# A graph transformer's first experts stage: inverse roots moved from GpSimd to VectorE, shares and second bias placed inside their pair

## The chip, the core and the metric

One core of a Trainium2 chip runs the whole program as one launch. The metric is the device time in microseconds (us), start to end. TensorE multiplies matrices and transposes, VectorE and ScalarE do element work, GpSimd does small element work and issues indirect DMAs, SyncE issues plain DMAs. The engines run their own instruction streams and meet at semaphores.

## The reference, cut to what matters

Two layers over 12500 nodes of 256 features. Each layer adds a graph convolution over 212500 edges and a linear attention to the nodes, and then a feed-forward part. The stage of this case ends the first layer:

```python
x = x + gcn_residual(xn) + mix(xn)        # two layer norms of its own: gcn's h, the mixer's output
tokens = layernorm(x)
logits = tokens @ router_w.T; probs = softmax(logits); top 2 of 8, shares sum to 1
out = tokens
for e in range(8):
    out = out + combine[:, e:e+1] * (gelu(tokens @ w1[e] + b1[e]) @ w2[e] + b2[e])
x = x + out
xn = layernorm(x)                         # goes to the second layer
```

So each node needs four inverse standard deviations here: of the convolution's output (H), of the mixer's output (MIX), of the sum before the experts (X1) and of the result (X2).

## The kernel before, in words

Nodes lie in 100 tiles of 125 rows; the stage (`finish_layer0`) works on pairs of tiles, 50 in all. It is a software pipeline: step i runs the experts ("moe") of pair i, the front of pair f = i + 1 (convolution, query, mixer, tokens, router, shares) and the back of pair b = i - 1 (next layer's normalized rows, keys, context). Every engine runs the same 32 slots a step, written out by hand in order; a hardware loop covers two steps, 24 times, and steps 0, 49 and the lone front before them and the lone back after them stand outside the loop. Step 49 has no front.

In each slot TensorE computes one first product (`up`) or one second product (`down`) of an expert, and the other work is dealt out among the slots. All fp32: a matmul is two records in the profile. `ps_up` and `ps_dn` have two buffers each; `ps_T` (transposes) and `ps_M` (the other products) have one each, so their users wait for each other in the written order.

What matters around the change:

- VectorE: `expert_sum(e, j)` (L1544) adds an expert's product to `acc`; TensorE's next `down` into this buffer waits for it (`dn_kept`). `statistics` (L1525, L1529) gives means and variances. `add_b2` (L1551) adds the shares times the second bias in slots 1 and 2, before the first expert's sum. `gcn_residual` in slot 13 has 5 operations a tile, `mixer_residual` in slot 20 has 3, `tokens` (L1658) stands in slot 23, router and shares (L1670 to L1706) in slots 27 and 28.
- GpSimd: `rstd` (L1457, L1460) makes each inverse root: add epsilon, then power -0.5, on 125x2 values. Between the roots it issues the step's 34 indirect DMAs (L1475), scatters of 128 records of 12 bytes each that sort the edges for the next layer. The cuts:

```python
shares = [0, RPP // 4, RPP * 5 // 12, RPP // 2, RPP]   # RPP = 34: 8, 6, 3 and 17 scatters
```

  The order is root X2, 8 scatters, root H, 6, root MIX, 3, root X1, 17. After a step's scatters are in the queue it raises `share_done`.
- SyncE: per step it loads x for the front (after the last reader of the old x, in gcn_residual), then the step's records and places (after `share_done`), and then it stores the back's rows.
- ScalarE: gelu (L1771), the copies of transposes and products out of PSUM, the exponentials; `keep_gates` (L1834) copies the turned shares in slots 30 and 31.
- TensorE: `turn_gates` (L2018) transposes the shares of pair f in slots 30 and 31, `second_bias` (L1915) multiplies them with the second bias in slots 0 and 1 of the next step; its second call waits for the first `add_b2`. `turn_tokens` stands in slots 24 and 25, `router` in 26 and 27.

Of the kernel before, what the change touches and what calls it, by code (L numbers as in the profile page):

```python
# [17 lines left out]
I32 = mybir.dt.int32  # L18
U32 = mybir.dt.uint32
BF16 = mybir.dt.bfloat16  # L20
ALU = mybir.AluOpType
# [1261 lines left out]
def finish_layer0(nc, k):  # L1283
# [11 lines left out]
    with ExitStack() as ctx:  # L1295
# [13 lines left out]
        neg_half = sb("neg_half", [P, TE])  # L1309
# [27 lines left out]
        rs = sb("rstds", [P, 4, TE])  # L1337
        rec = sb("rec", [LANES, 2, RPP, 3], I32)
# [7 lines left out]
        LN_X2, LN_H, LN_MIX, LN_X1 = range(4)  # L1346

# [8 lines left out]
        names = ("setup", "power_ready", "k_below", "k_exp", "share_done", "setup_mm", "consts", "x_free", "xs_ready",  # L1356
# [6 lines left out]
        (S.setup, S.power_ready, S.k_below, S.k_exp, S.share_done, S.setup_mm, S.consts, S.x_free, S.xs_ready,  # L1363
# [27 lines left out]
        def _(eng):  # L1391
# [24 lines left out]
            def run(i, n, turn, front=True, moe=True, back=True):  # L1416
                f, b = (i + 1 if moe else i), i - 1
                if front:
                    for j in range(TE):
                        if moe:  # L1420

                            eng.wait_ge(S.h_chain, f * 10 - 1 + j)
                        eng.dma_start(x[:, j, :], k.x[bass.ds(f * (P * TE) + j * P, P), :]).then_inc(x_in[j], 16)
# [20 lines left out]
        def _(eng):  # L1444
# [4 lines left out]
            eng.memset(neg_half[:], -0.5).then_inc(S.power_ready, 1)  # L1449
            eng.wait_ge(S.power_ready, 1)  # L1450
            eng.sem_inc(S.share_done, 1)

            def rstd(which, pair):

                eng.wait_ge(mv_ready[which], pair + 1)
                eng.nop(nofuse=True)
                eng.tensor_scalar(ve[:, which, :], mv[:, which, :, 1], LN_EPS, None, ALU.add).then_inc(rs_steps[which], 1)  # L1457
                eng.wait_ge(rs_steps[which], pair + 1)
                eng.nop(nofuse=True)
                eng.tensor_tensor(rs[:, which, :], ve[:, which, :], neg_half[:], ALU.pow).then_inc(rs_ready[which], 1)  # L1460

            def run(i, n, turn, front=True, moe=True, back=True):
                f, b = (i + 1 if moe else i), i - 1


                shares = [0, RPP // 4, RPP * 5 // 12, RPP // 2, RPP]

                def scatter(part):
                    if not moe:
                        return  # L1470
                    if part == 0:
                        eng.wait_ge(rec_in[n], turn * 32 + 32)
                        eng.nop(nofuse=True)
                    for r in range(shares[part], shares[part + 1]):
                        eng.indirect_dma_start(  # L1475
                            out=k.sorted_recs, out_offset=bass.IndirectOffsetOnAxis(ap=pos[:, n, r:r + 1], axis=0),
                            in_=rec[:, n, r, :], in_offset=None).then_inc(scattered[n], 16)
# [12 lines left out]
                scatter(3)  # L1490
                if moe and (not isinstance(i, int) or i > 0):
# [10 lines left out]
        def _(eng):  # L1502
# [28 lines left out]

            def run(i, n, turn, front=True, moe=True, back=True):
# [3 lines left out]
                def expert_sum(e, j):  # L1536
# [3 lines left out]
                    if e == 0:  # L1540
                        eng.wait_ge(S.acc_ready, i * TE + j + 1)
# [29 lines left out]
                def x_and_sums(j):  # L1571
                    t = f * TE + j
                    eng.wait_ge(x_in[j], f * 16 + 16)
                    if moe:
                        eng.wait_ge(S.h_chain, f * 10 - 1 + j)
# [34 lines left out]

                def gcn_residual():
# [1605 lines left out]
```

## Time and profile before

| | us |
|---|---|
| three runs | 11634.07, 11706.56, 11658.92 |
| median | 11658.92 |
| the profiled execution's own time | 11664.39 |
| its span in the profile | 11662.8 |
| TensorE busy in the span | 7992.8 (69%) |
| VectorE busy | 5967.6 (51%) |
| ScalarE busy | 1699.6 (15%) |
| GpSimd busy | 5827.4 (50%) |

In the profile PE is TensorE, PEld its weight load, DVE VectorE, ACT ScalarE, POOL GpSimd and SP SyncE. A group's row gives line, engine, operation, the tiles it writes and reads, count, busy time, mean duration, and the idle time just before it with what ended it. "Remote" is a signal whose giver the profile doesn't find, "issue" is idle time in which it sees no wait. Starts of matmuls are recorded, their ends are modelled. PEclk is the granted clock of TensorE as a share of 2.4 GHz.

### The profile page before, as it was taken

The page shows a single profiled execution, that of the slowest core. Times are in us where ns is not written, and L with a number is a line of the kernel's source. Part 1 is how long each engine was busy: PE and PEld are TensorE (multiplying, and loading weights), DVE is VectorE, ACT ScalarE, POOL GpSimd, SP SyncE. Part 2 cuts the span into 40 slices and gives each one's busy share as a digit, 9 for nine tenths or more (in the row PEclk, how much of TensorE's full clock was granted, in tenths as well). Part 3 has the DMA queues.
Part 4 walks back from the last instruction along what each step waited for, and adds up shares of the span by engine and source line. Part 5 has one row for each costly group of instructions (what it writes and reads, how often), then busy time and mean ns, then how long its engine had stood idle before and what let it go on. Part 6 is the DMA issues. An engine that isn't in the chain of part 4 may idle for free. (4 is left out here: it accounts for less than half of the span.)

```text
span 11662.8 us, 138544 instructions
## 1 busy us (share of the span) xinstructions
PE 7992.8 (69%) x34023; PEld 5782.8 (50%) x34023; DVE 5967.6 (51%) x19421; ACT 1699.6 (15%) x3225; POOL 5827.4 (50%) x6435
## 2 busy tenths in 40 slices
PE   4826666666666677776777776577777777777779
PEld 3614444444444455555555555355545554544547
DVE  5736665566666444444444444355455455555762
ACT  0000000000000233333333333000000000001210
POOL 2235555555555455555555555556555565551002
PEclk7657777777777788888888888688888887888989
DMA  1042222222222100000000000222222222222335
GB/s 46 28 114 83 84 83 84 81 86 84 84 84 82 31 14 13 13 13 13 13 14 13 13 13 12 61 82 89 84 85 85 83 88 85 84 84 77 94 84 166
DMA packets 464053, 737.22 MB, mean 63 GB/s; under 512 B 145169, under 2 KB 317487, under 8 KB 463067
## 3 DMA queue, kind: packets, MB, share of 16 engines
q0 software_dynamic: 235408, 493.09, 14.9%
q1 hardware_dynamic: 214944, 224.70, 6.8%
q10 hardware_dynamic: 13240, 15.44, 0.5%
q14 instruction: 435, 3.56, 0.1%
q8 instruction: 26, 0.43, 0.0%
HBM read 624.32 MB, written 108.50 MB: 63 GB/s over the span
## 5 line engine op out<-in xcount | busy, mean ns | idle before, releaser
L894 POOL DMA_INDIRECT sum_gathered<-table,sum_idx x3600 | 3491.9, 970 | 2385.7 <-PE sum_agg_res L959 1174.8
L959 PE MATMUL sum_agg_res<-sum_gathered,sum_lay 125*125 125x256 f32 x7200 | 2486.7, 487 | 1178.1 <-DVE sum_lay L925 403.7
L959 PEld LDWEIGHTS sum_agg_res<-sum_gathered,sum_lay 125*125 125x125 f32 x7200 | 1573.8, 235 | 1842.0 <-DVE all_sums L944 958.3
L944 DVE TENSOR_TENSOR all_sums<-all_sums,sum_agg_res 125x256 f32 x3600 | 1510.5, 420 | 1641.7 <-PE sum_agg_res L959 805.8
L1475 POOL DMA_INDIRECT sorted_recs<-fin_rec,fin_pos x1700 | 1709.4, 1006 | 497.6 <-issue 497.3
L925 DVE TENSOR_SCALAR sum_lay<-all_lane,sum_dloc_now,sum_w_now 125x125 f32<-125x125 f32 x3612 | 1268.3, 351 | 21.5 <-DVE sum_xn_tiles L1076 9.7
L1544 DVE SCALAR_TENSOR_TENSOR fin_acc<-fin_ps_dn,fin_comb,fin_acc 125x256 f32<-125x256 f32 x800 | 385.4, 482 | 1537.0 <-PE fin_ps_dn L1904 717.0
L1896 PE MATMUL fin_ps_up<-fin_tokens_T,fin_w 128*128 128x250 f32 x3200 | 976.1, 441 | 15.4 <-issue 9.2
L1904 PE MATMUL fin_ps_dn<-fin_w,fin_hidden 128*125 128x256 f32 x3200 | 844.6, 397 | 108.0 <-issue 67.1
L1896 PEld LDWEIGHTS fin_ps_up<-fin_tokens_T,fin_w 128*128 128x128 f32 x3200 | 678.6, 225 | 182.9 <-issue 86.6
L1904 PEld LDWEIGHTS fin_ps_dn<-fin_w,fin_hidden 128*125 128x125 f32 x3200 | 590.8, 194 | 223.7 <-issue 148.1
L1457 POOL TENSOR_SCALAR fin_var_eps<-fin_mean_var 125x2 f32<-125x2 f32 x200 | 44.3, 221 | 1122.3 <-DVE fin_mean_var L1529 1112.6
L1771 ACT ACTIVATE fin_hidden<-fin_ps_up,fin_b 128x250 f32<-128x250 f32 x800 | 375.3, 470 | 1045.9 <-PE fin_ps_up L1896 873.2
L2416 PE MATMUL sum_ps_C<-sum_x_T,sum_w 128*128 128x500 f32 x800 | 400.7, 625 | 145.6 <-ACT sum_x_T L2343 143.0
L1059 DVE CUSTOM_DVE_ANT_0 sum_junk<-sum_src_hot,sum_ps_rank 125x100 f32<-125x100 bf16 x1700 | 335.6, 253 | 175.6 <-DMA plan_w_g<-in_edge_weight,plan_row_i 163.6
L2425 PE MATMUL sum_ps_A<-sum_w,sum_low 128*125 128x256 f32 x1600 | 392.8, 390 | 35.4 <-ACT sum_low L2348 33.9
L1135 PE MATMUL sum_ps_rank<-sum_src_hot,sum_edges_after 125*125 125x100 bf16 x1700 | 209.2, 257 | 273.1 <-DVE sum_rank_now L1059 221.9
L2425 PEld LDWEIGHTS sum_ps_A<-sum_w,sum_low 128*125 128x125 f32 x1600 | 307.1, 193 | 163.8 <-issue 76.8
L1049 DVE TENSOR_TENSOR sum_src_hot<-sum_lane,steps_src_tile 125x400 bf16<-125x400 bf16 x425 | 243.4, 573 | 267.1 <-DMA plan_w_g<-in_edge_weight,plan_row_i 183.7
L1135 PEld LDWEIGHTS sum_ps_rank<-sum_src_hot,sum_edges_after 125*125 125x125 bf16 x1700 | 192.2, 172 | 378.5 <-DVE sum_rank_now L1059 274.2
L1915 PE MATMUL fin_ps_M<-fin_b,fin_comb_T 8*125 8x256 f32 x200 | 120.5, 703 | 292.4 <-DVE fin_acc L1551 278.0
L2673 POOL TENSOR_SCALAR slices_var_eps<-slices_mean_var 125x2 f32<-125x2 f32 x50 | 11.0, 219 | 615.9 <-DVE slices_mean_var L2716 603.8
(483 smaller groups left out, 10941.7 us busy)
## 6 DMA issues: line engine op xcount, KB each, us to landing
sum_gathered<-table,sum_idx POOLq DMA_INDIRECT x3600
sorted_recs<-fin_rec,fin_pos POOLq DMA_INDIRECT x1700
slice_weights<-slices_sw SPq DMA_DIRECT2D x50, 480.0 KB
out_sw<-slice_weights SPq DMA_DIRECT2D x50, 480.0 KB
deg_x_tiles<-in_x SPq DMA_DIRECT2D x100, 125.0 KB
sum_x_tiles<-in_x SPq DMA_DIRECT2D x100, 125.0 KB
fin_x<-in_x SPq DMA_DIRECT2D x100, 125.0 KB
x<-fin_acc SPq DMA_DIRECT2D x100, 125.0 KB
```

Source lines behind the costliest of these rows:

```text
L894: eng.indirect_dma_start(out=self.rows[:, s % self.RING, :], out_offset=None, in_=self.table, in_offset=bass.IndirectOffsetOnAxis(ap=self. ...
L925: ins = eng.tensor_scalar(self.lay[:, g % 2, l, :], k.lane[0:P, 0:P], self.dl[:, s:s + 1], self.wl[:, s:s + 1], ALU.is_equal, ALU.mult)
L944: eng.tensor_tensor(sums, sums, res, ALU.add).then_inc(self.added, 1)
L959: eng.matmul(self.res[s % self.RES][:, 0, :], self.lay[:, g % 2, l, :], self.rows[0:P, s % self.RING, :], start=True, stop=True).then_inc( ...
L1135: mm = eng.matmul(ps_rank[:, q, :], upper[:], hot[:, slot(b), q, :], start=False, stop=False, skip_group_check=True)
L1475: eng.indirect_dma_start(out=k.sorted_recs, out_offset=bass.IndirectOffsetOnAxis(ap=pos[:, n, r:r + 1], axis=0), in_=rec[:, n, r, :], in_o ...
L1544: eng.scalar_tensor_tensor(out=acc[:, n, j, :], in0=ps_dn[j][:, :], scalar=comb[:, n, j, e:e + 1], in1=acc[:, n, j, :], op0=ALU.mult, op1= ...
L1771: eng.activation(hid[:, e % 2, c, :], ps_up[c][:, :], ACT.Gelu, bias=b1[:, c, e:e + 1])\
L1896: mm = eng.matmul(ps_up[c][:, :], w1[:, e, m, c * H2:(c + 1) * H2], xtT[:, n, m, :, :], start=(m == 0), stop=(m == 1))
L1904: mm = eng.matmul(ps_dn[j][:, :], hid[:, e % 2, m, j * P:(j + 1) * P], w2[:, e, m, :], start=(m == 0), stop=(m == 1))
L2416: mm = eng.matmul(ps_C[u % 2][:, 0:T], w1[:, m, u * 128:(u + 1) * 128], xT[:, m, :], start=(m == 0), stop=(m == 1))
L2425: mm = eng.matmul(ps_A[j // 2][0:P, (j % 2) * D:(j % 2 + 1) * D], hid[:, u % 2, j * P:(j + 1) * P], w2[:, u, :], start=(u == 0 and j % 2 = ...
```

## The change

1. GpSimd makes no inverse roots any more. It waits for the records and issues the 34 scatters of a step in one go.
2. VectorE makes the four roots: epsilon added, a first guess by integer arithmetic on the bits, three Newton steps, 12 operations on 125x2 in all, cut into three pieces of four that lie in different slots (X2 in slots 0 to 2, H in 8 to 10, MIX in 17 to 19, X1 in 20 to 22).
3. For H and MIX gamma is joined with the subtraction of the mean in one operation, which needs no root (`gcn_scale` in slot 10, `mixer_scale` in slot 18). The root is applied together with beta (H) or with the addition to `acc` (MIX). This is one operation less a tile in each.
4. The transposes of the shares move from the end of the step before to slots 19 and 20 of their own pair, the bias products to slots 21 and 23, their additions to slots 22 and 24, behind the sum of expert 4. Tokens' transposes and router move back one slot, the router's and shares' work on VectorE is spread over slots 28 to 31. Waits on `ps_T` and `ps_M` follow the new order.

```diff
 GpSimd, run:
-                if back:
-                    rstd(LN_X2, b)
-                scatter(0)
-                if front:
-                    rstd(LN_H, f)
-                scatter(1)
-                if front:
-                    rstd(LN_MIX, f)
-                scatter(2)
-                if front:
-                    rstd(LN_X1, f)
-                scatter(3)
+                eng.wait_ge(rec_in[n], turn * 32 + 32)
+                eng.nop(nofuse=True)
+                for r in range(RPP):
+                    eng.indirect_dma_start(
+                        out=k.sorted_recs, out_offset=bass.IndirectOffsetOnAxis(ap=pos[:, n, r:r + 1], axis=0),
+                        in_=rec[:, n, r, :], in_offset=None).then_inc(scattered[n], 16)
 VectorE:
+            def inverse_root(which, pair, first, last):
+
+                v, y, r = ve[:, which, :], root[:, which, :], rs[:, which, :]
+                for step in range(first, last):
+                    if step == 0:
+                        eng.wait_ge(mv_ready[which], pair + 1)
+                        eng.nop(nofuse=True)
+                        ins = eng.tensor_scalar(v, mv[:, which, :, 1], LN_EPS, None, ALU.add)
+                    else:
+                        eng.wait_ge(rs_steps[which], pair * 11 + step)
+                        if step == 1:
+                            ins = eng.tensor_scalar(y.bitcast(I32), v.bitcast(I32), 1, None, ALU.logical_shift_right)
+                        elif step == 2:
+                            ins = eng.tensor_scalar(r.bitcast(I32), y.bitcast(I32), -1.0, ROOT_SEED, ALU.mult, ALU.add)
+                        elif step % 3 == 0:
+                            ins = eng.scalar_tensor_tensor(out=y, in0=r, scalar=-0.5, in1=r, op0=ALU.mult, op1=ALU.mult)
+                        elif step % 3 == 1:
+                            ins = eng.tensor_tensor(y, y, v, ALU.mult)
+                        else:
+                            ins = eng.scalar_tensor_tensor(out=r, in0=y, scalar=1.5, in1=r, op0=ALU.add, op1=ALU.mult)
+                    ins.then_inc(rs_ready[which] if step == 11 else rs_steps[which], 1)
...
+                def gcn_scale():
+                    eng.wait_ge(mv_ready[LN_H], f + 1)
+                    eng.nop(nofuse=True)
+                    for j in range(TE):
+                        eng.scalar_tensor_tensor(out=h[:, j, :], in0=h[:, j, :], scalar=mv[:, LN_H, j, 0:1],
+                                                 in1=half_gamma[:], op0=ALU.subtract, op1=ALU.mult)\
+                           .then_inc(S.h_chain, 1)
...
                 def add_b2(j):
 
                     eng.wait_ge(S.b2_done, i * TE + j + 1)
-                    eng.wait_ge(S.xt_added, i * TE + j + 1)
+                    eng.wait_ge(S.dn_kept, i * 16 + B2_AFTER * 2 + j + 3)
...
-                        if slot == 1 or slot == 2:
-                            add_b2(slot - 1)
+                        if slot == 22 or slot == 24:
+                            add_b2(slot // 2 - 11)
...
+                        if slot < 3:
+                            inverse_root(LN_X2, b, slot * 4, slot * 4 + 4)
...
+                        if 8 <= slot < 11:
+                            inverse_root(LN_H, f, slot * 4 - 32, slot * 4 - 28)
...
 TensorE:
-                        if slot < 2:
-                            second_bias(slot)
+                        if slot == 19 or slot == 20:
+                            turn_gates(slot - 19)
+                        elif slot == 21 or slot == 23:
+                            second_bias(slot // 2 - 10)
...
-                        elif slot == 24 or slot == 25:
-                            turn_tokens(slot - 24)
-                        elif slot == 26 or slot == 27:
-                            router(slot - 26)
-                        elif slot == 30 or slot == 31:
-                            turn_gates(slot - 30)
+                        elif slot == 25 or slot == 26:
+                            turn_tokens(slot - 25)
+                        elif slot == 27 or slot == 28:
+                            router(slot - 27)
```

## Rows read from the trace of the kernel before

**Rows 1.** The page, its head line: span and instructions
```profile
span 11662.8 us, 138544 instructions
```

**Rows 2.** Windows: columns, then one 700 us stretch of the stage
```profile
core 0: us, PE busy (x) PEld busy (x) DVE busy (x) ACT busy (x) POOL busy (x), PEclk, DMA share, GB/s
...
4600.00:5300.00 700.00, 502.45 (x2065) 380.91 (x2064) 289.95 (x933) 222.89 (x430) 379.28 (x420) 0.82 0.06 13
```

**Rows 3.** The tile of means: duration ns, first and last start
```profile
L1658 DVE TENSOR_SCALAR fin_tokens<-fin_acc,fin_mean_var,fin_rstds x100: 405/410/415, 3867.8 to 7262.9; 125x256 f32<-125x256 f32 x100
```

**Rows 4.** Waits of 4600 to 5300 us: total us, times, longest us
```profile
PE fin_ps_M L1915 <- DVE fin_acc L1551: 57.4, 9, 8.8
...
PE fin_ps_T L1951 <- DVE fin_tokens L1658: 19.5, 10, 2.0
...
DVE fin_acc L1544 <- remote: 136.0, 25, 8.8
```

**Rows 5.** Timeline from 5030 us: start, us, instruction, idle before, releaser
```profile
5030.75 1.18 POOL L1475 DMA_INDIRECT sorted_recs<-fin_rec,fin_pos  x1 [0.20 <-issue]
...
5034.96 1.97 PE L1904 MATMUL fin_ps_dn<-fin_w,fin_hidden 128*125 128x256 f32 x8
...
5037.17 1.10 PE L1904 MATMUL fin_ps_dn<-fin_w,fin_hidden 128*125 128x256 f32 x4 [0.23 <-issue]
...
5040.91 0.48 DVE L1544 SCALAR_TENSOR_TENSOR fin_acc<-fin_ps_dn,fin_comb,fin_acc 125x256 f32<-125x256 f32 x1 [1.95 <-remote]
...
5049.40 0.48 DVE L1544 SCALAR_TENSOR_TENSOR fin_acc<-fin_ps_dn,fin_comb,fin_acc 125x256 f32<-125x256 f32 x1 [8.01 <-remote]
...
5051.18 0.96 POOL L1475 DMA_INDIRECT sorted_recs<-fin_rec,fin_pos  x1 [0.30 <-issue]
...
5055.04 0.48 DVE L1544 SCALAR_TENSOR_TENSOR fin_acc<-fin_ps_dn,fin_comb,fin_acc 125x256 f32<-125x256 f32 x1 [5.16 <-remote]
```

**Rows 6.** Last pair: GpSimd's lines from 7289.3 to 7332.1, then timeline
```profile
L1475 POOL DMA_INDIRECT sorted_recs<-fin_rec,fin_pos x34 | 32.7, 961 | 10.3 <-issue 10.3
...
7304.99 0.48 DVE L1544 SCALAR_TENSOR_TENSOR fin_acc<-fin_ps_dn,fin_comb,fin_acc 125x256 f32<-125x256 f32 x1 [4.47 <-remote]
...
7325.41 2.07 PE L1931 MATMUL fin_ps_M<-fin_w_k,fin_next_norm_T 128*125 128x256 f32 x4 [20.42 <-issue]
...
7337.43 0.48 DVE L1544 SCALAR_TENSOR_TENSOR fin_acc<-fin_ps_dn,fin_comb,fin_acc 125x256 f32<-125x256 f32 x1 [31.95 <-remote]
```

**Rows 7.** Windows: three stretches with late TensorE signals
```profile
5037.15:5055.10 17.95, 6.95 (x16) 3.64 (x16) 2.74 (x16) 0.28 (x2) 11.49 (x12) 0.60 0.04 5
...
5110.00:5126.50 16.50, 4.80 (x12) 2.43 (x12) 2.77 (x8) 0.51 (x2) 10.84 (x13) 0.57 0.04 6
...
7299.30:7337.40 38.10, 13.69 (x39) 8.70 (x38) 0.97 (x2) 2.36 (x7) 24.89 (x26) 0.64 0.02 2
```

**Rows 8.** Windows: three stretches in which the work flows
```profile
5062.10:5109.20 47.10, 43.26 (x193) 34.58 (x192) 23.77 (x77) 19.94 (x39) 24.96 (x28) 0.94 0.07 17
...
5128.60:5180.00 51.40, 44.50 (x195) 35.42 (x195) 24.98 (x82) 20.07 (x39) 27.32 (x30) 0.93 0.07 17
...
5072.70:5100.60 27.90, 27.48 (x124) 21.72 (x124) 16.37 (x49) 14.27 (x28) 11.77 (x13) 1.00 0.04 10
```

**Rows 9.** Windows: from one fall of TensorE's clock to its next rise
```profile
5040.56:5067.87 27.31, 12.42 (x29) 8.11 (x30) 5.74 (x15) 3.77 (x7) 15.33 (x18) 0.50 0.06 13
```

**Rows 10.** Lines of 3900 to 7300 us on VectorE, two sizes
```profile
L1695 DVE TENSOR_TENSOR fin_gate<-fin_gate 125x2 f32<-125x2 f32 x49 | 8.0, 164 | 1.7
...
L1647 DVE TENSOR_TENSOR fin_mix<-fin_mix,fin_mix_gamma 125x256 f32<-125x256 f32 x98 | 36.9, 418 | 0.0
```

**Rows 11.** Timeline of SyncE's queue: loads of x and records
```profile
5091.88 0.76 SPq L1423 DMA_DIRECT2D fin_x<-in_x  x2
...
5109.24 0.26 SPq L1430 DMA_DIRECT2D fin_rec<-rec_d  x1
```

**Rows 12.** GpSimd's scatter line by itself: duration min/median/max in ns
```profile
L1475 POOL DMA_INDIRECT sorted_recs<-fin_rec,fin_pos x1700: 954/958/3363, 3868.0 to 7331.1; - x189
```

More of the change, by code:

```diff
@@ L1337, in finish_layer0 @@
         rs = sb("rstds", [P, 4, TE])
+        root = sb("roots", [P, 4, TE])
         rec = sb("rec", [LANES, 2, RPP, 3], I32)
@@ L1346, in finish_layer0 @@
         LN_X2, LN_H, LN_MIX, LN_X1 = range(4)
+        ROOT_SEED = 1597463007.0
+        B2_AFTER = 4
         w_in = sem("w_in")
@@ L1448, in _, with run @@
                          channel_multiplier=1).then_inc(spare_lanes, 1)
-            eng.memset(neg_half[:], -0.5).then_inc(S.power_ready, 1)
-            eng.wait_ge(S.power_ready, 1)
             eng.sem_inc(S.share_done, 1)
-            def rstd(which, pair):
-                eng.wait_ge(mv_ready[which], pair + 1)
+            def run(i, n, turn, front=True, moe=True, back=True):
+                if not moe:
+                    return
+                eng.wait_ge(rec_in[n], turn * 32 + 32)
@@ L1456, in rstd @@
                 eng.nop(nofuse=True)
[L1457 to L1477, printed above, removed]
-                if back:
-                    rstd(LN_X2, b)
-                scatter(0)
-                if front:
-                    rstd(LN_H, f)
-                scatter(1)
-                if front:
-                    rstd(LN_MIX, f)
-                scatter(2)
-                if front:
-                    rstd(LN_X1, f)
-                scatter(3)
-                if moe and (not isinstance(i, int) or i > 0):
@@ L1734, in run @@
                             query_softmax(slot - 8)
+                        elif slot == 10:
+                            gcn_scale()
                         elif slot == 13:
@@ L1840, in run @@
                             gelu(e, c)
+                        if slot == 20 or slot == 21:
+                            keep_gates(slot - 20)
                     if front:
@@ L1908, in second_bias @@
                 def second_bias(j):
-                    if j == 0:
-                        eng.wait_ge(S.r_kept, i * TE + TE)
+                    if j == 1:
+                        eng.wait_ge(S.acc_ready, i * TE + 1)
+                    elif front:
+                        eng.wait_ge(S.mix_kept, f * TE + TE)
                     else:
-                        eng.wait_ge(S.acc_ready, i * TE + 1)
+                        eng.wait_ge(S.k_kept, b * TE + TE)
                     eng.wait_ge(S.cT_kept, i * TE + j + 1)
@@ L2005, in turn_tokens @@
                 def turn_tokens(j):
-                    eng.wait_ge(S.xT_kept if j else S.qT_kept, f * TE + (1 if j else TE))
+                    if j == 1:
+                        eng.wait_ge(S.xT_kept, f * TE + 1)
+                    elif moe:
+                        eng.wait_ge(S.cT_kept, i * TE + TE)
+                    else:
+                        eng.wait_ge(S.qT_kept, f * TE + TE)
                     eng.wait_ge(S.xt_ready, f * TE + j + 1)
@@ L2010, in router @@
                 def router(j):
-                    eng.wait_ge(S.r_kept if j else S.mix_kept, f * TE + (1 if j else TE))
+                    if j == 1:
+                        eng.wait_ge(S.r_kept, f * TE + 1)
+                    elif moe:
+                        eng.wait_ge(S.acc_ready, i * TE + TE)
+                    else:
+                        eng.wait_ge(S.mix_kept, f * TE + TE)
                     eng.wait_ge(S.xT_kept, f * TE + j + 1)
```

106 lines of the change are left out of this document (58 added, 48 removed).

## Prediction, made before the changed kernel ran

> **What bounds the kernel now.** I read the page first, then windows over the stage that the diff touches, then the waits of one even stretch, and last the timeline of single pairs. The span is 11662.8 us [rows 1]. Only the first layer's experts stage is edited. Its fronts (one a pair of tiles) start their token step from 3867.8 to 7262.9 us [rows 3]: 49 intervals, so a pair takes 3395.1 / 49 = 69.3 us. In 700 us of it TensorE is busy 502, VectorE 290, GpSimd 379 [rows 2]. No engine is full. The 2065 matmul records in 700 us are 2065 / 700 x 69.3 = 204 a pair. Where the work flows best, 124 of them take 27.9 us at the full clock of 2.4 GHz, 4.44 a microsecond [rows 8]; at that rate a pair would be 46 us. So 23 us of each pair are lost, and the reader should ask where.
>
> The waits name part of it. In ten pairs TensorE idles 57.4 us for the first bias addition (L1551) and 19.5 us for the tokens (L1658) [rows 4]. But VectorE's expert sums (L1544) also wait 136.0 us on "remote", a signal whose giver the profile doesn't find, and that is the clue. In the timeline of one pair [rows 5] GpSimd starts a run of scatters (L1475) at 5030.75. TensorE's second-product matmuls are done, by their modelled ends, at 5036.93 and 5038.27 us; the sums that need nothing else start at 5040.91 and 5049.40. The last sum starts at 5055.04, about 3 us after the last of 17 scatters (5051.18 + 0.96). So while GpSimd issues scatters one behind the other, TensorE's completions reach the others late, after the first five or so scatters; when the run is over all is prompt again. In the 17.95 and 16.5 us of two such stretches TensorE issues 16 and 12 matmuls [rows 7], 0.9 and 0.7 a microsecond. I call such a stretch "held".
>
> The last pair of the stage is the test within this trace. It has no front, so GpSimd takes no roots between, and its 34 scatters stand in one row [rows 6]. There the held stretch lasts from 7299.3 to 7337.4, 38.1 us with 39 matmuls, 1.0 a microsecond [rows 7]: one sum starts at 7304.99, the next at 7337.43, after 31.95 us of idleness on "remote", and one TensorE product has 20.42 us of idleness before it [rows 6]. The clock goes with it: the mean grant is 0.64 in that stretch [rows 7], and in a normal pair it is at 0.50 (1.2 GHz) for 27.3 us, rising only after work has flowed again [rows 9].
>
> **The change part by part.**
>
> 1. *GpSimd loses its four roots.* It now waits once for the records and then issues all 34 scatters without a break. Today the four roots cut them into 8, 6, 3 and 17. A scatter takes 0.96 us and the idle time before it 10.3 / 34 = 0.30 [rows 6], so the run is 34 x 1.26 = 42.8 us. GpSimd itself has room: 42.8 of at least 69 us. When does it start? SyncE loads x when gcn_residual has finished with it (5091.88) and the records next, today at 5109.24, when GpSimd has released its share [rows 11]. After the change GpSimd's queue is far ahead, so the record load follows the x load at once, and the run starts a few us after slot 13 of every pair. It never waits for anything after that, so it is unbroken.
>
> The held stretch of a pair thus becomes the last pair's: 38.1 us with 39 matmuls, in place of today's. The other 204 - 39 = 165 matmuls flow. Their rate comes from the long flowing stretches, 193 in 47.1 us and 195 in 51.4 us [rows 8]; both contain the wait for tokens, 19.5 / 10 = 2.0 us [rows 4], which the change removes (part 2): 193 / 45.1 = 4.28 and 195 / 49.4 = 3.95, mean 4.11. They start with TensorE at half clock, so the recovery is in them. New pair: 38.1 + 165 / 4.11 = 38.1 + 40.1 = 78.2 us, which is 8.9 above 69.3. The first pair's and the last pair's work is not in that: 48 pairs have the new run, 48 x 8.9 = +427 us.
>
> Bounds. Low: held 3 us less with 36 matmuls, the rest at the best rate: 35.1 + 168 / 4.44 = 72.9, +173 us. High: the whole run of 42.8 us held, at the lowest rate of [rows 7], 12 / 16.5 = 0.73 (31 matmuls), the rest at 3.95: 42.8 + 173 / 3.95 = 86.6, +830 us. I take the middle, since it is a measured run of the same 34 scatters in the same pipeline.
>
> 2. *Roots on VectorE.* 48 operations on 125x2 come in. Such an operation is 164 ns [rows 10], and with the pipeline's gap I take 0.2 us: 9.6 us a pair. Joining gamma to the mean and the reciprocal deviation to the residual takes away four operations of 418 ns [rows 10], 1.7 us. VectorE's load goes from 290 / 700 x 69.3 = 28.7 to about 37 us a pair, under half of the new pair. The pieces of four, 0.8 us, lie in slots in which VectorE waits for TensorE, so I cost them at nothing; without that cover twelve pieces would be 9.6 us a pair. The removed wait of the tokens is booked in part 1.
>
> 3. *Shares turned and second bias inside the pair.* The transposes leave slots 30 and 31 for 19 and 20, the bias products slots 0 and 1 for 21 and 23, the additions slots 1 and 2 for 22 and 24. This removes TensorE's wait for L1551, 5.7 us a pair [rows 4]. It is not in the flowing stretches of [rows 8], so it is not counted again; today it stands at the end of the held stretch. The number of products is the same. In their new place they are handshakes within the new run, and each costs a late signal. The new waits (the additions for the sum of expert 4, the router for the additions) have work of two slots behind them: nothing, against a late signal of up to 10 us that the high bound has.
>
> A rule speaks against part 2 as well. The scatters take 958 ns in the median and up to 3363 [rows 12]. If half of the 48 new VectorE operations fell into the run and each held a scatter for its own 164 ns, the run would be 3.9 us longer and the pair 3.9 x (1 - 1 / 4.11) = 3.0 us, +142 us. The Trainium skill, "SBUF — State Buffer", section "SBUF: two separate sides", says that a VectorE operation in a two-port mode locks GpSimd out, so that it can't write the descriptors of its DMAs. No row tells whether a 125x2 operation does that; by the rule it would be the +142, by the row's median nothing. I take nothing.
>
> **Rivals.**
>
> *A, faster: the held time doesn't grow with the run.* Then the last pair's 31.95 us have another cause, such as leaving the loop and running instructions for the first time, and a pair has one held stretch as today, (17.95 + 16.5) / 2 = 17.2 us with 14 matmuls: 17.2 + 190 / 4.11 = 63.4 us, -5.9 x 48 = -283, 11376 us. For it: only one long run is in the trace. Against: within a run of 17 the sums come later and later, and the late ones end with the run, not before [rows 5]. It decides where the held stretch x satisfies x + (204 - x) / 4.11 = 69.3: under 26 us the change pays. Chance 0.17.
>
> *B, within 1%:* the held stretch grows to 23 to 29 us only, because the signals come oftener than in the last pair. 1% is 117 us or 2.4 us a pair. 11660 us, chance 0.11.
>
> *C, VectorE's pieces add to the rest:* each of the twelve holds up an expert sum, 9.6 us more a pair: 87.8, 12550 us. Against: VectorE idles 410 of 700 us [rows 2]. Chance 0.05.
>
> *Forecast:* the run of 34 holds each pair as it holds the last one. Chance 0.67.
>
> **The numbers.** Against its own span the profiled execution would be 11662.8 + 427 = 12090 us. Its own time of 11664.4 us is 5.5 us above the median of the three runs, 11658.9. So I predict 11658.9 + 427 = 12086 us. The forecast's own range is 11830 (+173) to 12490 (+830). The range that is to hold 8 in 10 leaves out A and takes in B: 11600 to 12490. About 1% is what a measurement of this kernel can tell from no change. Faster 0.17 (A), same 0.11 (B), slower 0.72 (the forecast and C).
>
> **What would show it.** Right: 34 scatters in a row in each pair at 1.26 us; VectorE's expert sums waiting on "remote" for 10 us and more; TensorE's granted clock in the stage below today's 0.82, near 0.7; a pair of 78 us; GpSimd's busy time down, TensorE's waits for L1551 and L1658 gone. Wrong: long runs with prompt sums (A), or pairs in which TensorE waits for a sum that stands behind a root on VectorE (C). The most doubtful step is that one pair at the stage's end stands for 48 in the loop.

## The result, and the profile after

| | before | after |
|---|---|---|
| median of 8 runs each, same chip, us | 11672.79 | 12531.27 |
| range, us | 11634.07 to 11706.56 | 12499.84 to 12553.86 |
| ratio after / before | | 1.0735, 95% interval 1.0715 to 1.0754 |
| span of the profiled execution, us | 11662.8 | 12542.5 |

The change costs 858 us, 7.4%. The prediction had the sign and +427 us; its range ended at 12490, 41 us short.

The page of after: the head line, the busy line, the granted clock in 40 slices, and three groups (busy us, mean ns, idle before and its releasers).

```profile
span 12542.5 us, 141279 instructions
...
PE 8039.2 (64%) x34023; PEld 5822.0 (46%) x34023; DVE 6299.5 (50%) x21621; ACT 1686.8 (13%) x3225; POOL 5567.5 (44%) x6034
...
PEclk7657777777777777777877787768888888888989
...
L1459 POOL DMA_INDIRECT sorted_recs<-fin_rec,fin_pos x1700 | 1642.9, 966 | 2754.5 <-DMA fin_pos<-pos_d 2251.4
...
L1539 DVE SCALAR_TENSOR_TENSOR fin_acc<-fin_ps_dn,fin_comb,fin_acc 125x256 f32<-125x256 f32 x800 | 386.3, 483 | 2119.6 <-remote 1562.1
...
L1949 PE MATMUL fin_ps_M<-fin_w_router,fin_tokens_T 128*125 128x8 f32 x400 | 80.5, 310 | 1327.1 <-DVE fin_logit L1669 866.6
```

The tile of the means, the same row as [rows 3]:

```profile
L1657 DVE TENSOR_SCALAR fin_tokens<-fin_acc,fin_mean_var,fin_rstds x100: 394/411/579, 3892.7 to 8247.2; 125x256 f32<-125x256 f32 x100
```

A pair now takes (8247.2 - 3892.7) / 49 = 88.9 us, where it took 69.3. The 49 intervals give 959.4 us. The stage starts 24.9 us later (3892.7 against 3867.8 in [rows 3]), and what follows its last start is 104.6 us shorter (12542.5 - 8247.2 = 4295.3 against 4399.9): 959.4 + 24.9 - 104.6 = 879.7, the whole difference of the spans. Apart from the first front and the end of the last pairs, those two parts are code that is the same in both kernels; what follows the last start took 4250 to 4389 us in the runs below that have scatters in the stage, so it varies by more than 100 us between programs in which that code is nearly the same. The time went into the pairs. VectorE's expert sums (L1539) wait on "remote" 1562.1 us, GpSimd waits 2251.4 us for its records and never for a result, and the router's product (L1949) has 1327 us of idleness before it. Both traces hold 34023 matmul records, so the work of TensorE is the same.

Windows of after; the columns are those of [rows 2]. The first row is the same 700 us, the other three are one pair, from one end of a held stretch to the next (where the last one begins is a choice: it has the 38.1 us of the stretch in [rows 7], so its length proves nothing):

```profile
4600.00:5300.00 700.00, 404.75 (x1635) 308.83 (x1635) 284.42 (x1096) 175.07 (x342) 255.28 (x266) 0.77 0.04 10
4708.30:4728.00 19.70, 14.55 (x49) 11.82 (x50) 9.67 (x44) 4.41 (x8) 0.00 (x0) 0.70 0.04 10
4728.00:4758.90 30.90, 27.64 (x125) 20.85 (x123) 21.90 (x81) 14.18 (x29) 5.22 (x5) 1.00 0.07 22
4758.90:4797.00 38.10, 7.14 (x35) 5.47 (x35) 4.03 (x14) 3.42 (x6) 27.76 (x29) 0.66 0.02 1
```

Waits of 4600 to 5300 us (total, times, longest), to be laid beside [rows 4]:

```profile
POOL sorted_recs L1459 <- DMA fin_pos<-pos_d: 366.4, 8, 50.3
DVE fin_acc L1539 <- remote: 241.2, 9, 35.3
...
PE fin_ps_M L1949 <- DVE fin_logit L1669: 173.4, 6, 31.2
```

Nine waits of VectorE share 241.2 us, up to 35.3 us each; before, 25 waits shared 136.0 with 8.8 at most. The timeline shows why:

```profile
4707.65 0.48 DVE L1539 SCALAR_TENSOR_TENSOR fin_acc<-fin_ps_dn,fin_comb,fin_acc 125x256 f32<-125x256 f32 x1 [34.97 <-remote]
...
4708.26 1.01 PE L1949 MATMUL fin_ps_M<-fin_w_router,fin_tokens_T 128*125 128x8 f32 x4 [31.24 <-DVE fin_logit L1669]
...
4716.75 1.11 PE L1912 MATMUL fin_ps_up<-fin_tokens_T,fin_w 128*128 128x250 f32 x4 [1.07 <-ACT fin_hidden L1787]
...
4721.94 0.47 PE L1943 MATMUL fin_ps_T<-all_ident,fin_xn 125*128 125x125 f32 x1 [4.08 <-DVE fin_sum_self L1576]
...
4752.41 1.18 POOL L1459 DMA_INDIRECT sorted_recs<-fin_rec,fin_pos  x1 [49.30 <-DMA fin_pos<-pos_d]
...
4758.99 0.69 PE L1933 MATMUL fin_ps_M<-fin_b,fin_comb_T 8*125 8x256 f32 x2 [2.28 <-DVE fin_acc L1546]
...
4765.98 1.11 PE L1920 MATMUL fin_ps_dn<-fin_w,fin_hidden 128*125 128x256 f32 x4
...
4794.49 0.96 POOL L1459 DMA_INDIRECT sorted_recs<-fin_rec,fin_pos  x1 [0.30 <-issue]
4796.97 1.01 PE L1949 MATMUL fin_ps_M<-fin_w_router,fin_tokens_T 128*125 128x8 f32 x4 [29.88 <-issue]
```

The scatters run from 4752.41 to 4795.45 without a break. A bias product still starts at 4758.99, after 2.28 us of waiting. From 4765.98 on TensorE has nothing that it may start, until 4796.97, 1.5 us after the last scatter. Then it needs three restarts: at 4708.26 (the same point one pair earlier), at 4716.75 for gelu, and at 4721.94 after 4.08 us for VectorE's sums. So this pair consists of 38.1 us with 35 matmul records, most of them in its first 8 us, 19.7 us of recovery with 49 at a granted clock of 0.70, and 30.9 us of flow with 125 at 1.00. It is one pair, and they differ. In seven neighbouring pairs TensorE's long wait is 22.5 to 31.2 us. In six of them VectorE's late sum starts 0.9 to 5.3 us after the last scatter has ended; in the seventh (4875.12) it starts 4.0 us before that end, and VectorE then waits another 7.15 us for TensorE's next product.

### The profile page after: what moved, and what is told of

The parts are those of the page before. It is cut to its first block and busy times, and to the rows that moved or that the text cites. A ratio compares the mean times of both kernels' runs of the same rounds, so it can differ in the third digit from the quotient of the medians.

```text
span 12542.5 us, 141279 instructions
## 1 busy us (share of the span) xinstructions
PE 8039.2 (64%) x34023; PEld 5822.0 (46%) x34023; DVE 6299.5 (50%) x21621; ACT 1686.8 (13%) x3225; POOL 5567.5 (44%) x6034
## 5 line engine op out<-in xcount | busy, mean ns | idle before, releaser
L1459 POOL DMA_INDIRECT sorted_recs<-fin_rec,fin_pos x1700 | 1642.9, 966 | 2754.5 <-DMA fin_pos<-pos_d 2251.4
L1539 DVE SCALAR_TENSOR_TENSOR fin_acc<-fin_ps_dn,fin_comb,fin_acc 125x256 f32<-125x256 f32 x800 | 386.3, 483 | 2119.6 <-remote 1562.1
L1920 PE MATMUL fin_ps_dn<-fin_w,fin_hidden 128*125 128x256 f32 x3200 | 999.8, 454 | 57.3 <-DVE fin_acc L1539 57.3
L1949 PE MATMUL fin_ps_M<-fin_w_router,fin_tokens_T 128*125 128x8 f32 x400 | 80.5, 310 | 1327.1 <-DVE fin_logit L1669 866.6
L1912 PE MATMUL fin_ps_up<-fin_tokens_T,fin_w 128*128 128x250 f32 x3200 | 891.4, 407 | 47.6 <-ACT fin_hidden L1787 45.5
L1920 PEld LDWEIGHTS fin_ps_dn<-fin_w,fin_hidden 128*125 128x125 f32 x3200 | 695.0, 227 | 216.7 <-issue 101.3
L1949 PEld LDWEIGHTS fin_ps_M<-fin_w_router,fin_tokens_T 128*125 128x125 f32 x400 | 82.6, 275 | 1355.8 <-DVE fin_logit L1669 883.9
L1912 PEld LDWEIGHTS fin_ps_up<-fin_tokens_T,fin_w 128*128 128x128 f32 x3200 | 620.0, 207 | 178.4 <-ACT fin_hidden L1787 82.5
L2458 PE MATMUL sum_ps_A<-sum_w,sum_low 128*125 128x256 f32 x1600 | 394.2, 391 | 38.1 <-ACT sum_low L2381 38.1
L2823 PE MATMUL slices_ps_acc<-slices_xn,slices_sw 125*128 125x257 f32 x800 | 231.2, 441 | 121.4 <-DVE slices_sw L2774 121.4
```

The lines of the kernel that those rows point to most:

```text
L1459: eng.indirect_dma_start(out=k.sorted_recs, out_offset=bass.IndirectOffsetOnAxis(ap=pos[:, n, r:r + 1], axis=0), in_=rec[:, n, r, :], in_o ...
L1539: eng.scalar_tensor_tensor(out=acc[:, n, j, :], in0=ps_dn[j][:, :], scalar=comb[:, n, j, e:e + 1], in1=acc[:, n, j, :], op0=ALU.mult, op1= ...
L1912: mm = eng.matmul(ps_up[c][:, :], w1[:, e, m, c * H2:(c + 1) * H2], xtT[:, n, m, :, :], start=(m == 0), stop=(m == 1))
L1920: mm = eng.matmul(ps_dn[j][:, :], hid[:, e % 2, m, j * P:(j + 1) * P], w2[:, e, m, :], start=(m == 0), stop=(m == 1))
L2458: mm = eng.matmul(ps_A[j // 2][0:P, (j % 2) * D:(j % 2 + 1) * D], hid[:, u % 2, j * P:(j + 1) * P], w2[:, u, :], start=(u == 0 and j % 2 = ...
```

## The experiments

The kernel before was measured again on three other chips, and its medians there are the bases of the ratios: 11537.08 us (for cuts as before and paced2), 11713.15 (for drain5, before_paced2 and paced2_landed) and 11562.95 (for drain3, drain10, drain17 and before_drain5). The time of a pair, from the row of the means' tile in each, is the finer measure, but it comes from one profiled execution, and the bases differ by 1.5% from chip to chip. A difference of about 1 us a pair between two chips is therefore not shown. All diffs are against the changed kernel unless said.

**Does the run of 34 do it, or the rest of the change?** First the cuts of the kernel before, made by waiting for the same statistics:

```diff
+                cuts = {RPP // 4: LN_H, RPP * 5 // 12: LN_MIX, RPP // 2: LN_X1}
                 for r in range(RPP):
+                    if front and r in cuts:
+                        eng.wait_ge(mv_ready[cuts[r]], i + 2)
```

> The changed kernel with one edit: GpSimd's 34 scatters of a step are cut into 8, 6, 3 and 17 again, by waiting for the same four statistics as before the change; the roots stay on VectorE. Theory H (a long unbroken run of scatters holds back TensorE's completion signals): the pair falls from 88.9 us to 69.3 or a little less, since the waits for L1551 and for the tokens are gone; total 11450 to 11700 us. Rival R (the roots on VectorE or the new places of the shares and the bias cost the time): the pair stays at 85 to 89 us, total 12300 to 12550.

Then the scatters taken out of the stage altogether, in both kernels: all 1700 stand behind the last pair, with their loads, where nothing covers them. The total time says nothing there, the pair does.

```diff
 GpSimd, run:
-                for r in range(RPP):
-                    eng.indirect_dma_start(...)
 GpSimd and SyncE, behind pipeline(eng, run):
+            with eng.Fori(0, NP // 2) as m:
+                for n in range(2):
+                    (load of records, 34 scatters, wait for their landing)
```

> The changed kernel, with all 1700 scatters moved behind the pipeline into a loop of their own, with a load of the records before each 34; the total is longer by that loop (50 times about 50 us), only the pair's length in the pipeline counts. Theory H: a pair takes 48 to 54 us. Rival R: over 80 us.

> The kernel before, its scatters moved behind the pipeline in the same way. Theory H: a pair takes 52 to 60 us, a few us more than in the changed kernel without scatters (the waits for the first bias addition and for the tokens): this is what the rest of the change is worth. Rival R: the pair is shorter than that of the changed kernel without scatters.

The tile of the means in the three, in the order cuts as before, after without scatters, before without scatters:

```profile
L1663 DVE TENSOR_SCALAR fin_tokens<-fin_acc,fin_mean_var,fin_rstds x100: 405/410/415, 3834.5 to 7470.9; 125x256 f32<-125x256 f32 x100
```
```profile
L1654 DVE TENSOR_SCALAR fin_tokens<-fin_acc,fin_mean_var,fin_rstds x100: 404/410/415, 3855.7 to 6541.1; 125x256 f32<-125x256 f32 x100
```
```profile
L1654 DVE TENSOR_SCALAR fin_tokens<-fin_acc,fin_mean_var,fin_rstds x100: 406/410/416, 3843.4 to 6491.9; 125x256 f32<-125x256 f32 x100
```

That is 74.2, 54.8 and 54.1 us a pair, all three on one chip. Without scatters the two kernels differ by 36.9 / 49 = 0.75 us a pair, so roots on VectorE, joined gamma and moved shares together cost 0.8 us. (The two expectations were 48 to 54 us for the changed kernel, just missed, and a few us more for the kernel before, which was wrong in sign: the changed one is slower.) The scatters cost 69.3 - 54.1 = 15.2 us before and 88.9 - 54.8 = 34.1 us after. In 4600 to 5300 us of the two kernels without scatters no wait on "remote" is left. With the old cuts 14.7 of the 19.6 us come back (11805.23 us, ratio 1.0228, interval 1.0191 to 1.0264). The other 4.9 don't, and here the expectation was missed. Waits of 4600 to 5300 us in the kernel with the old cuts:

```profile
DVE fin_acc L1545 <- remote: 110.2, 17, 12.7
PE fin_ps_M L1955 <- issue: 109.8, 20, 10.3
```

The row of the changed kernel without scatters in that stretch, with the columns of [rows 2], and its wait for the moved bias addition:

```profile
4600.00:5300.00 700.00, 600.01 (x2613) 462.78 (x2612) 448.83 (x1747) 274.69 (x538) 0.00 (x0) 0.93 0.05 14
PE fin_ps_M L1930 <- DVE fin_acc L1543: 29.0, 13, 2.2
```

So TensorE waits 2.2 us a pair there with no scatter in sight, and the whole pair runs at 2613 / 700 = 3.73 matmul records a microsecond.

In the kernel with the old cuts the sums wait less than in [rows 4], but the router's and the other products on `ps_M` now have 109.8 us of idleness before them. That the same 8, 6, 3 and 17 meet a handshake that stops TensorE for longer in the new order would fit this; no run separates it, and it stays open.

**Is it GpSimd being busy, or its DMAs?** The changed kernel without scatters in the stage, but with 34 additions on 125x256 values on GpSimd in each step (work added, the scatters behind as above):

```diff
+                for r in range(34):
+                    eng.tensor_scalar(busy_out[:], busy_in[:], 1.0, None, ALU.add).then_inc(S.busy_done, 1)
+                    eng.wait_ge(S.busy_done, i * 34 + r + 1)
```

> The changed kernel with all scatters moved behind the pipeline (54.8 us a pair), and in their place 34 element operations of GpSimd on 125x256 values in a row per step, without any DMA. If a busy GpSimd or its signals hold the others back, sums come late again and the pair grows to 65 us or more. If it is the indirect DMAs: the pair stays within 2 us of 54.8 (a few us more if the operations block VectorE's access to the memory that both use).

Its group on GpSimd in 4600 to 5300 us, and its tile of the means:

```profile
L1460 POOL TENSOR_SCALAR fin_busy_out<-fin_busy_in 125x256 f32<-125x256 f32 x432 | 376.2, 871 | 324.2 <-DVE fin_acc L1638 259.0 <-POOL fin_busy_out L1460 65.2
```
```profile
L1664 DVE TENSOR_SCALAR fin_tokens<-fin_acc,fin_mean_var,fin_rstds x100: 411/482/578, 3903.7 to 6626.8; 125x256 f32<-125x256 f32 x100
```

An addition takes 871 ns, close to a scatter's 958, and a pair takes 55.6 us, 0.8 more than without. No wait of VectorE for "remote" is among the waits of that stretch. A busy GpSimd isn't it; indirect DMAs issued one behind the other are. What of them does it, GpSimd's issuing or the transfers themselves, no run separates: none sends the same records from another engine.

**Spacing and draining.** Two scatters after each expert sum, in the changed kernel and in the kernel before (roots on GpSimd, between the same scatters as near as the pacing lets them):

```diff
                 for r in range(RPP):
+                    if r % 2 == 0 and r // 2 < 16:
+                        eng.wait_ge(S.dn_kept, i * 16 + 3 + r // 2)
```

> The changed kernel with one edit: two scatters are issued after each of VectorE's sixteen expert sums of the step, so no run is longer than the time between sums allows. Theory H: sums come on time, the held stretches of 30 us are gone, a pair takes 50 to 58 us, total 10650 to 11000 us. If holding depends on the share of time that GpSimd issues and not on unbroken runs: a pair of 65 us or more, since 43 us of issuing are now spread over the whole pair. Rival R: no change, 12500.

> The kernel before (roots on GpSimd, shares and bias in their old places), its scatters issued two after each expert sum. Without scatters it was 0.8 us a pair quicker than the changed kernel without scatters. Theory H alone: a pair of about 62 us as in the paced changed kernel, total 3% under the kernel before. If the roots on VectorE also suffer while the signals are held (their 48 signals a pair wait too), this kernel is quicker than the paced changed kernel by 2 us a pair or more, total 4% under the kernel before. If GpSimd's roots wait behind queued scatters: slower than that, a pair of 65 us.

A wait for the landing of what was issued, after every fifth scatter, and both together with a landing wait every fourth:

```diff
+                    if r and r % 5 == 0:
+                        eng.wait_ge(scattered[n], turn * (16 * RPP) + 16 * r)
```

> The changed kernel; GpSimd waits after every five scatters until all of them have landed, which the traces put at two to three us. The run starts at the same place, but is cut into seven groups. Theory H, backlog form (something fills up over five or six scatters and empties when they have landed): the held stretches shrink to a few us a pair, the pair takes 56 to 62 us, total below the kernel before by 3 to 5%. If it is the unbroken succession at 1.26 us as such, whatever has landed: a pause of 2 us changes little, the pair stays at 80 us or more.

> The changed kernel, two scatters after each expert sum, and before every fifth, ninth and so on GpSimd also waits until the ones before have landed. In the paced kernel the records come late, so that GpSimd catches up with 8 to 10 scatters in a row at a step's end, and there TensorE's signals come up to 11 us late. Theory H: that catching up is broken, a pair takes 55 to 60 us against 62.7, total 5 to 6% under the kernel before. Rival: the waits for landing make GpSimd the bound, 34 x 1.26 + 8 x 2.5 = 63 us a pair.

| kernel | us | ratio (95% interval) | us a pair |
|---|---|---|---|
| paced2 | 11177.14 | 0.9691 (0.966 to 0.9722) | 62.7 |
| before_paced2 | 11314.11 | 0.9649 (0.9619 to 0.9679) | 62.1 |
| drain5 | 11132.13 | 0.9494 (0.9453 to 0.9534) | 59.8 |
| paced2_landed | 11098.28 | 0.9464 (0.9436 to 0.9492) | 58.1 |

The tile of the means in paced2, before_paced2, drain5 and paced2_landed:

```profile
L1660 DVE TENSOR_SCALAR fin_tokens<-fin_acc,fin_mean_var,fin_rstds x100: 405/411/415, 3836.0 to 6910.2; 125x256 f32<-125x256 f32 x100
```
```profile
L1659 DVE TENSOR_SCALAR fin_tokens<-fin_acc,fin_mean_var,fin_rstds x100: 405/410/414, 3875.3 to 6916.3; 125x256 f32<-125x256 f32 x100
```
```profile
L1660 DVE TENSOR_SCALAR fin_tokens<-fin_acc,fin_mean_var,fin_rstds x100: 396/412/596, 3914.7 to 6843.6; 125x256 f32<-125x256 f32 x100
```
```profile
L1663 DVE TENSOR_SCALAR fin_tokens<-fin_acc,fin_mean_var,fin_rstds x100: 394/412/630, 3873.2 to 6719.9; 125x256 f32<-125x256 f32 x100
```

Pacing helps, but paced2 missed its expectation of 50 to 58 us a pair: the records of a step come late, so scatters catch up in runs, and the hold is back in them. The other three lie where they were expected. Timeline of paced2 in such a run, fourteen scatters from 4695.12 to 4712.5:

```profile
4709.31 0.16 DVE L1521 SCALAR_TENSOR_TENSOR fin_roots<-fin_rstds 125x2 f32<-125x2 f32 x1 [1.07 <-DVE fin_rstds L1519]
...
4712.18 1.28 ACT L1790 ACT_TABLE_LOAD   x1 [11.88 <-remote]
...
4713.53 0.16 DVE L1525 SCALAR_TENSOR_TENSOR fin_rstds<-fin_roots,fin_rstds 125x2 f32<-125x2 f32 x1 [1.21 <-DVE fin_roots L1523]
```

Here VectorE's own signals are late too: a step of a root waits 1.07 and 1.21 us for the step before it on the same engine, and ScalarE waits 11.88. The landing wait in drain5's timeline on GpSimd is short:

```profile
4706.96 0.96 POOL L1462 DMA_INDIRECT sorted_recs<-fin_rec,fin_pos  x1 [0.30 <-issue]
4709.82 0.96 POOL L1462 DMA_INDIRECT sorted_recs<-fin_rec,fin_pos  x1 [1.89 <-DMA sorted_recs<-fin_rec,fin_pos]
```

1.89 us here, 155.3 us over 70 such waits in 4600 to 5300 us (2.2 on average, 5.3 at most), six times a step, and the runs can't be longer than five. No run only paused GpSimd without waiting for the landing, so which of the two cures isn't separated. The Trainium skill, "DMA: Bandwidth & Descriptors", section "Anatomy of one DMA — SWDGE (gpsimd) path", gives a DMA issued from GpSimd a fixed cost of about 2.0 us, most of it the receipt of the write; the wait of 1.89 us agrees.

**The dose.** Take as an estimate that each scatter past the sixth of an unbroken run holds the signals for as long as it lasts, 34.1 / (34 - 6) = 1.22 us. The sixth is read off one stretch [rows 5]. Then the length of the groups sets the time. The same landing wait after every third, tenth and seventeenth scatter, and drain5's in the kernel before:

> The changed kernel, with GpSimd waiting for the landing of its scatters after every third. Theory (each scatter past the sixth of an unbroken run holds TensorE's signals for another 1.22 us; this is 34.1 us over 34 - 6 = 28 scatters): no signal is held, but eleven waits of 1.9 us beside 34 x 1.26 us make GpSimd's step 63.7 us, longer than the pair without scatters (54.8), so GpSimd becomes the bound: 64 to 65 us a pair, ratio to before 0.98. Rival (landing waits cure as such, and the oftener the better): 58 us or less a pair, ratio 0.95 or less.

> The changed kernel, with a wait for the landing after every tenth scatter: runs of 10, 10, 10 and 4. Theory: 3 x 4 = 12 scatters past a sixth one, 12 x 1.22 = 14.6 us over the 54.8 us of a pair without scatters: 69.4 us a pair, ratio 1.00. Rival (any break cures, the number in a run doesn't count): about 60 us as with groups of five, ratio 0.95.

> The changed kernel, with one wait for the landing in the middle: two runs of 17. Theory: 2 x 11 = 22 scatters past a sixth one, 26.8 us: 81.6 us a pair, ratio 1.05. Rival (the hold needs a run longer than 17 to form): 70 us a pair or less, ratio 1.00 or less.

> The kernel before, roots on GpSimd, with a wait for the landing of its scatters before every fifth (number 5, 10, 15 and so on of the 34). Theory: no run longer than five, 59.8 us a pair as in the changed kernel with the same waits plus up to 2 us because the roots stand in GpSimd's queue behind landing waits: 60 to 62 us, ratio 0.955 to 0.965. Rival (the changed roots and shares are needed for the gain): 65 us or more, ratio 0.98.

The tile of the means in drain3, drain10, drain17 and before_drain5:

```profile
L1660 DVE TENSOR_SCALAR fin_tokens<-fin_acc,fin_mean_var,fin_rstds x100: 394/411/631, 3861.4 to 6993.9; 125x256 f32<-125x256 f32 x100
```
```profile
L1660 DVE TENSOR_SCALAR fin_tokens<-fin_acc,fin_mean_var,fin_rstds x100: 395/411/587, 3835.0 to 7272.4; 125x256 f32<-125x256 f32 x100
```
```profile
L1660 DVE TENSOR_SCALAR fin_tokens<-fin_acc,fin_mean_var,fin_rstds x100: 394/410/632, 3828.6 to 7973.8; 125x256 f32<-125x256 f32 x100
```
```profile
L1661 DVE TENSOR_SCALAR fin_tokens<-fin_acc,fin_mean_var,fin_rstds x100: 405/410/416, 3855.6 to 6849.7; 125x256 f32<-125x256 f32 x100
```

| kernel | us | ratio (95% interval) | us a pair | expected |
|---|---|---|---|---|
| drain3 | 11312.11 | 0.979 (0.9745 to 0.9835) | 63.9 | 64 to 65 |
| drain10 | 11572.13 | 1.0023 (1.0002 to 1.0045) | 70.2 | 69.4 |
| drain17 | 12262.97 | 1.0624 (1.0575 to 1.0673) | 84.6 | 81.6 |
| before_drain5 | 11179.0 | 0.9665 (0.9629 to 0.97) | 61.1 | 60 to 62 |

The order is as expected and three of the four are within 1 us; drain17 is 3 us above, which two recoveries a pair would explain but no run separates. The rivals are out (any break cures: 60 for drain10; a hold needs more than 17: 70 for drain17; the oftener the better: 58 for drain3). The rule is rough all the same: for groups of five it gives 54.8, and drain5 took 59.8. Its trace has a few late signals:

```profile
DVE fin_acc L1542 <- remote: 14.5, 5, 5.7
ACT fin_hidden L1790 <- remote: 22.0, 7, 5.7
```

And GpSimd is nearly full there: of 700 us it is busy 393.0, waits 155.3 for landings, loses 109.2 to issue, and only 42.7 are left in which it waits for records. How the 5.0 us divide between the two isn't shown.

In drain3 the bound has changed engine. Waits of 4600 to 5300 us in drain3 (first three rows), drain10 and drain17:

```profile
POOL sorted_recs L1462 <- DMA sorted_recs<-fin_rec,fin_pos: 245.5, 119, 3.5
SPq L1432 <- POOLq L1468: 615.6, 11, 57.2
DVE fin_acc L1634 <- DMA table<-fin_next_norm: 127.8, 22, 13.6
```
```profile
DVE fin_acc L1542 <- remote: 64.6, 16, 11.2
```
```profile
DVE fin_acc L1542 <- remote: 226.4, 29, 17.9
```

GpSimd waits 245.5 of 700 us for landings, is busy 356 and loses 75.7 to issue: it hardly rests (24.1 us of waiting for records), so pairs come at its pace, 34 x 1.26 + 11 x 1.9 = 63.7 us. How that reaches the other engines stands in the two rows below it: SyncE's load of the records (L1432) waits for `share_done`, the stores of the back's rows stand behind it in SyncE's queue, and VectorE may not write the new `acc` (L1634) before the old one is stored. No sum waits on "remote" in that stretch. VectorE's waits on "remote" are 64.6 us in 10 pairs with runs of ten and 226.4 in 8.3 pairs with runs of seventeen.

before_drain5 is the kernel before with one line of waits added, 3.4% faster. VectorE does wait there for X2's root behind landing waits:

```profile
DVE fin_next_norm L1566 <- POOL fin_rstds L1460: 132.5, 12, 13.2
```

132.5 us, and the pair is 1.3 us above drain5's. The two ran on different chips, though. By the ratios, each to its own base, they are 1.7% apart, about 4 us a pair, and they differ in the places of the shares and in where the runs are cut as well. So what roots on VectorE are worth once little is held is somewhere between nothing and 4 us a pair, and it isn't shown more closely. The best of all kernels are paced2_landed and drain5, 5% under before; their intervals overlap.

## Why the prediction was right in kind and wrong in size

**The length of the held stretch, right; its products, too many.** The last pair of the trace of before stood for the 48 others: from 10 us after its first scatter to the late sum it was 38.1 us with 39 matmuls [rows 7]. The same mark set in seven neighbouring pairs after the change gives 37.4, 34.0, 29.1, 38.1, 38.1, 38.1 and 38.1 us, mean 36.1, so the length is well met. But they hold 25, 21, 29, 27, 25, 25 and 29 matmul records, 26 on average. Windows of after: two of the stretches between the held ones, then two held ones:

```profile
4875.12:4933.85 58.73, 46.83 (x180) 35.40 (x181) 34.58 (x135) 19.06 (x38) 10.93 (x12) 0.85 0.06 15
4971.92:5022.02 50.10, 44.13 (x182) 33.79 (x183) 34.58 (x135) 19.05 (x38) 7.84 (x8) 0.91 0.06 17
5022.02:5060.14 38.12, 7.99 (x25) 5.77 (x24) 0.97 (x2) 2.96 (x5) 24.93 (x27) 0.54 0.02 1
5113.99:5152.10 38.11, 7.95 (x25) 5.81 (x23) 0.97 (x2) 2.96 (x5) 24.89 (x26) 0.54 0.02 1
```

The run is 42.8 to 43.1 us in the pairs looked at, as worked out. Rival A, no growth with the run, is out, by the dose above all.

**"The other 204 - 39 = 165 matmuls flow", mis-sized.** This is the step that failed. The prediction gave them 165 / 4.11 = 40.1 us and said of the stretches of [rows 8] that they "start with TensorE at half clock, so the recovery is in them". Outside the held stretches six pairs after the change have 1089 records in 316.3 us, 3.44 a microsecond: 52.7 us a pair with 181.5 records. The three parts of what is missing:

- Sixteen more products fall outside, since the held stretch carries 26 and not 39: 181.5 / 4.11 = 44.2 us, +4.0.
- 4.11 is too fast for a step even when nothing is held. The changed kernel without scatters has 3.73 (its row above), with a wait of 2.2 us for the bias addition in place of the 2.0 us for the tokens that the prediction took out: 181.5 / 3.73 = 48.7 us, +4.5.
- What is left, 52.7 - 48.7 = +4.1 (before rounding), I put down to leaving a hold; it is found by subtraction: TensorE comes back at half clock and waits for statistics, xn and sums that VectorE could only start once its signals came. It varies. From the late sum to the next first scatter the six pairs take 39.3 to 48.8 us, with 157 records in each.

With the held stretch 2.0 us shorter that is 4.0 + 4.5 + 4.1 - 2.0 = 10.6, the difference between 88.8 in these pairs and 78.2. The parts are estimates: a record astride a border counts in both windows, and 3.73 is from another chip.

The recovery could be seen before. The pair of [rows 5] is 72.85 us long, from 5037.15 to 5110.00, longer than the mean: 17.95 us held, 47.10 of flow, 0.80, and between the first two this (windows of the kernel before; the neighbours are of [rows 7] and [rows 8]):

```profile
5055.10:5062.10 7.00, 1.07 (x2) 0.49 (x2) 3.46 (x10) 1.98 (x3) 2.00 (x3) 0.50 0.01 2
```

7.0 us with 2 matmuls. I had taken it to go with the bias wait. In the next pair the gap between the two kinds of stretch is only 2.1 us (5126.50 to 5128.60). The model's own check would have shown that something was missing: rival A's sum gave the pair of before 63.4 us where the trace had 69.3. Of these 5.9 us the rate is the larger part: the kernel before without scatters has 2644 records in the same 700 us, 3.78 a microsecond, and 17.2 + 190 / 3.78 = 67.5.

With 88.7 in place of 78.2 the 48 pairs give 19.4 x 48 = 931 us, and 851 with the 24.9 - 104.6 us outside the intervals, where the spans differ by 880.

**Roots, joined gamma and shares at nothing, right.** The 0.75 us a pair between the kernels without scatters is 37 us over the 49 intervals. Rival C, 9.6 us a pair from VectorE's pieces, gave 87.8 us and 12550 us, and is worth a warning: it is within 20 us of the result and its cause is wrong, since those same pieces cost 0.8 us once the scatters are gone. The wait for the moved bias addition (2.28 us at 4758.99) is no late signal: it is there in the same length without scatters. The prediction put it at nothing; it is part of the rate above.

**The lock of VectorE on GpSimd, taken at nothing, right.** GpSimd's scatters by their own line, after:

```profile
L1459 POOL DMA_INDIRECT sorted_recs<-fin_rec,fin_pos x1700: 952/958/1932, 3888.0 to 8231.0; - x189
```

The median is 958 ns as in [rows 12], with 48 more VectorE operations a pair and a maximum of 1932 instead of 3363. A median hides a few slow ones, so look at the run from 4752.41: sixteen of the 48 operations start in it, not half, all beside its first six scatters, and these took 1.18, 0.96, 1.17, 0.96, 0.96 and 0.96 us. That is some 0.4 us at most, where the prediction's case against itself had 3.9. The rule of "SBUF — State Buffer" (the Trainium skill, section "SBUF: two separate sides") would have been +142 us by the prediction's estimate; no row shows it for operations on 125x2 values.

**The clock.** Predicted near 0.7 in the stage, measured 0.77 where [rows 2] has 0.82: a held TensorE issues so little that its half clock can cost little there; what it costs lies in the recovery, 0.70 in the pair shown.

## What to carry to other kernels

Before two schedules are compared, work out the time of the known one with the same model; what is missing there (5.9 us a pair here) may be missing in the forecast too. A rate taken from the stretches that flow best is too fast for a whole step. Indirect DMAs on GpSimd should not be issued one behind the other beside a pipeline that lives on semaphores: after every five (or every four, with pacing) wait for their landing, if GpSimd has the 2 us, and count that sum against the step, since it can become the bound. A part of a queue that looks like an interruption, four small roots here, may be what keeps a run short.

## What the runs showed of the hardware

Indirect DMAs of 128 x 12 bytes, issued 1.26 us apart by GpSimd without a break, delay the completion signals of the compute engines. The first late ones came beside the sixth scatter of a run in [rows 5] and beside the ninth in the pair from 4752.41. With a landing wait after every third no late signal was left in 700 us, with one after every fifth a few, and with groups of ten and seventeen VectorE's waits on "remote" were 64.6 and 226.4 us. It lasts until 1 to 5 us after the run. With 34 of them one product of TensorE starts after 29.88 us of idleness and one of VectorE's sums after 34.97. In a run of fourteen (paced2) signals of VectorE to itself are late too, with waits of 1.1 to 1.2 us. GpSimd being busy with elements for the same time does nothing of the sort. Where the signals queue is not visible in any trace and wasn't settled. One smaller thing: with GpSimd adding 125x256 values, VectorE's operation for the tokens had a median of 482 ns and a maximum of 578, where it has 410 and 415 in the changed kernel without scatters and without these additions (the rows of that tile above).
